# The causal row maximum: mask by TensorE, maximum over two heads at a time

## The edit

The mask of the 32 tiles that cross the diagonal is added in PSUM by one more matmul for each: identity (bfloat16) times a 128x128 causal tile, accumulated onto the last 128 columns of the score tile. Two heads of one tile go into two neighbouring banks that form one tensor, and VectorE takes the maximum over both in one `tensor_reduce` of 128 x 2 x n; there are 24 of these for a group where there were 48 operations. The custom operation and its accumulator read are gone. In the main loop both banks of the pair are written at positions with an even head, and TensorE waits until the pair before has been read; in the stage of group 0 there are two pairs of banks. The maxima of the left and the right half of the keys are kept apart and joined by one more small VectorE operation for each group.

```diff
--- before.py
+++ after.py
@@ -25,7 +25,8 @@
 NSTEP = len(STEPS)
 NPOS = NSTEP * GH
 
-MX_TILES = [(c, i, h) for c, tiles in ((0, (2, 3, 1, 0, 4, 5, 6, 7)), (1, (7, 6, 5, 4))) for i in tiles for h in range(GH)]
+HP = GH // 2
+MX_TILES = [(c, i, pair) for c, tiles in ((0, (2, 3, 1, 0, 4, 5, 6, 7)), (1, (7, 6, 5, 4))) for i in tiles for pair in range(HP)]
 NMX = len(MX_TILES)
 KEEP_STEPS = (3, 4, 6, 7)
 LT_UNITS = [(half, k) for half in (1, 0) for k in range(KT)]
@@ -71,7 +72,7 @@
     return first, (c + 1) * CH - first
 
 
-assert NMX == NPOS
+assert 2 * NMX == NPOS
 
 
 class Turn:
@@ -118,7 +119,7 @@
         ident = sb("ident", [P, P])
         identb = sb("identb", [P, P], BF16)
         one = sb("one", [1, 2])
-        causal = sb("causal", [P, CH], BF16)
+        causal = sb("causal", [P, P], BF16)
         wv = sb("wv", [P, 2, KT, E], F32R)
         wqk = sb("wqk", [P, 2, KT, SLOTS, P], F32R)
         bqk = sb("bqk", [P, SLOTS])
@@ -149,7 +150,8 @@
         vals_all = sb("vals", [P, NJ * PAIRS * GH * VSTEP + BLK - D - 1])
         vals = vals_all[:, 0:NJ * PAIRS * GH * VSTEP].rearrange("p (j t q d) -> p j t q d", j=NJ, t=PAIRS, q=GH)
         nothing = sb("nothing", [P, 19])
-        mx = sb("mx", [P, GH, NJ])
+        mx = sb("mx", [P, NC, GH, NJ])
+        mxx = sb("mxx", [P, GH * NJ])
         cs = sb("cs", [P, CPARTS, GH * NJ], BF16)
         ct = sb("ct", [CPARTS * GH * NJ, P], BF16)
         prob = sb("prob", [P, PR, GH, CH])
@@ -181,7 +183,9 @@
         dsc = o_rows[:, 0:E // BLK, :].rearrange("p n c -> p (n c)")
         wv_full = pair[:, 0, :, :].rearrange("p n c -> p (n c)").rearrange("p (k n) -> p k n", k=KT)
         z = (gated, th)
-        bank = [ctx.enter_context(nc.psum_tensor(f"bank{i}", [P, CH], F32)) for i in range(8)]
+        duo = [ctx.enter_context(nc.psum_tensor(f"duo{i}", [P, 2, CH], F32)) for i in range(2)]
+        bank = [duo[i // 2][:, i % 2, :] for i in range(4)]
+        bank += [ctx.enter_context(nc.psum_tensor(f"bank{i}", [P, CH], F32)) for i in range(4, 8)]
         scratch = nc.dram_tensor("qk_parts", (2, P, PARTS, T), BF16, kind="Internal").ap()
 
 
@@ -226,6 +230,7 @@
         q0_in, k0_in, qk1_in = ([sem(f"{n}_in{i}") for i in range(2)] for n in ("q0", "k0", "qk1"))
         v_done = sem("v_done")
         v_read = sem("v_read")
+        mx_set = sem("mx_set")
         mx_done = sem("mx_done")
         mx_read = sem("mx_read")
         cs_step = sem("cs_step")
@@ -441,7 +446,7 @@
             pool.wait_ge(pool_step, 2)
             nc.gpsimd.affine_select(out=ident[:, :], in_=ident[:, :], compare_op=ALU.not_equal, fill=1.0,
                                     base=0, pattern=[[-1, P]], channel_multiplier=1).then_inc(pool_step, 1)
-            nc.gpsimd.affine_select(out=causal[:, CH - P:CH], in_=causal[:, CH - P:CH], compare_op=ALU.is_ge, fill=LOWEST,
+            nc.gpsimd.affine_select(out=causal[:, :], in_=causal[:, :], compare_op=ALU.is_ge, fill=LOWEST,
                                     base=0, pattern=[[-1, P]], channel_multiplier=1).then_inc(consts, 1)
             pool.wait_ge(pool_step, 3)
             nc.gpsimd.tensor_copy(identb[:, :], ident[:, :]).then_inc(pool_step, 1)
@@ -648,20 +653,28 @@
                                               start=(k == 0 and n == 0), stop=(k == KT - 1 and n == len(SPLIT_TERMS) - 1))
             mm.then_inc(v_done, 1)
 
-        def mx_bank(m, first):
-
-            return bank[m % 4] if first else bank[BANK_MX + m % 2]
+        def mx_banks(m, first):
+
+            return duo[0 if first and m % 2 else 1]
 
         def pe_mx(pe, g, m, par, first=False):
 
-            c, i, h = MX_TILES[m]
+            c, i, pair = MX_TILES[m]
             n = min((i + 1) * P - c * CH, CH)
+            diag = (i + 1) * P <= (c + 1) * CH
+            dst = mx_banks(m, first)
             if not first:
-                pe.wait_ge(mx_read, count(NMX * g + m + 1))
-            elif m >= 4:
-                pe.wait_ge(mx_read, MXR0 + m - 4 + 1)
-            nc.tensor.matmul(mx_bank(m, first)[:, 0:n], qs[par][0:KROWS, h, i * P:(i + 1) * P],
-                             ks[par][0:KROWS, h, c * CH:c * CH + n], start=True, stop=True).then_inc(mx_done, 1)
+                pe.wait_ge(mx_read, count(NMX * g + m))
+            elif m >= 2:
+                pe.wait_ge(mx_read, m - 1)
+            for r in range(2):
+                mm = nc.tensor.matmul(dst[:, r, 0:n], qs[par][0:KROWS, 2 * pair + r, i * P:(i + 1) * P],
+                                      ks[par][0:KROWS, 2 * pair + r, c * CH:c * CH + n], start=True, stop=not diag,
+                                      skip_group_check=True)
+                if diag:
+                    mm = nc.tensor.matmul(dst[:, r, n - P:n], identb[:, :], causal[:, :], start=False, stop=True,
+                                          skip_group_check=True)
+            mm.then_inc(mx_done, 1)
 
         def pe_ct(pe, g):
             pe.wait_ge(cs_done, count(g + 1))
@@ -745,8 +758,8 @@
                         pe.wait_ge(exp_done, count(NPOS * g + i + 1))
                         nc.tensor.matmul(bank[BANK_ST + i % 2][:, 0:n], ks[par][:, h, j * P:(j + 1) * P],
                                          qs[par][:, h, first:first + n], start=True, stop=True).then_inc(st_done, 1)
-                        if not (last and s == SLOTS - 1):
-                            pe_mx(pe, g + 1, i, 1 - par)
+                        if not (last and s == SLOTS - 1) and h % 2 == 0:
+                            pe_mx(pe, g + 1, i // 2, 1 - par)
                         for n_f in GATED_AT[i]:
                             pe_gated(pe, b, s, n_f // GATED, n_f % GATED)
                     if k:
@@ -867,15 +880,15 @@
             pe.wait_ge(credit, 5)
             pe.wait_ge(q0_in[0], 16 * TERMS)
             pe.wait_ge(k0_in[0], 16 * TERMS)
-            for m in range(4 * GH):
+            for m in range(4 * HP):
                 pe_mx(pe, 0, m, 0, True)
             pe.wait_ge(qk1_in[0], 16 * 2 * TERMS)
-            for m in range(4 * GH, NMX):
+            for m in range(4 * HP, NMX):
                 pe_mx(pe, 0, m, 0, True)
             pe.wait_ge(setup_low, 8)
             pe.wait_ge(wd_low, 4)
             pe.wait_ge(ones_done, 1)
-            pe.wait_ge(mx_read, MXR0 + NMX)
+            pe.wait_ge(mx_read, NMX)
             pe.wait_ge(v_read, NJ)
             pe_ct(pe, 0)
             with pe.Fori(0, B - 1) as b:
@@ -952,29 +965,21 @@
                 op.then_inc(v_read, 1)
 
         def dve_mx(dve, g, m, first=False):
-            c, i, h = MX_TILES[m]
+            c, i, pair = MX_TILES[m]
             n = min((i + 1) * P - c * CH, CH)
-            src = mx_bank(m, first)[:, 0:n]
-            dst = mx[:, h, i:i + 1]
             dve.wait_ge(mx_done, count(NMX * g + m + 1))
-            if i * P < (c + 1) * CH:
-
-                if c:
-                    dve.wait_ge(mx_read, count(MXR0 + NMX * g + MX_TILES.index((0, i, h)) + 1))
-                dve.sem_inc(held_dve, 1)
-                nc.vector.tensor_tensor_reduce(src, src, causal[:, CH - n:CH], 1.0, dst if c else LOWEST,
-                                               ALU.add, ALU.max, dst).then_inc(mx_read, 1)
-            else:
-                nc.vector.tensor_reduce(dst, src, AX.X, ALU.max).then_inc(mx_read, 1)
+            nc.vector.tensor_reduce(mx[:, c, 2 * pair:2 * pair + 2, i], mx_banks(m, first)[:, :, 0:n], AX.X, ALU.max).then_inc(mx_read, 1)
 
         def dve_cs(dve, g):
 
-            dve.wait_ge(mx_read, count(MXR0 + NMX * (g + 1)))
+            dve.wait_ge(mx_read, count(NMX * (g + 1)))
             dve.wait_ge(ct_done, count(g))
-            flat = mx[:, :, :].rearrange("p h i -> p (h i)")
-            nc.vector.tensor_scalar(cs[:, 0, :], flat, -1.0, None, ALU.mult).then_inc(cs_step, 1)
-            dve.wait_ge(cs_step, count(g + 1))
-            nc.vector.scalar_tensor_tensor(out=cs[:, 1, :], in0=flat, scalar=-1.0, in1=cs[:, 0, :],
+            low, high = (mx[:, c, :, :].rearrange("p h i -> p (h i)") for c in range(NC))
+            nc.vector.tensor_tensor(mxx[:, :], low, high, ALU.max).then_inc(cs_step, 1)
+            dve.wait_ge(cs_step, count(2 * g + 1))
+            nc.vector.tensor_scalar(cs[:, 0, :], mxx[:, :], -1.0, None, ALU.mult).then_inc(cs_step, 1)
+            dve.wait_ge(cs_step, count(2 * g + 2))
+            nc.vector.scalar_tensor_tensor(out=cs[:, 1, :], in0=mxx[:, :], scalar=-1.0, in1=cs[:, 0, :],
                                            op0=ALU.mult, op1=ALU.subtract).then_inc(cs_done, 1)
 
         def dve_turn(dve, g, s, c):
@@ -1006,8 +1011,8 @@
                 for k in range(NSTEP):
                     for h in range(GH):
                         i = GH * k + h
-                        if not (last and s == SLOTS - 1):
-                            dve_mx(dve, g + 1, i)
+                        if not (last and s == SLOTS - 1) and h % 2 == 0:
+                            dve_mx(dve, g + 1, i // 2)
                         unit = k // 3
```

(5 more changed lines are left out.)

## The program it belongs to

```python
xn = _layernorm(x)                                   # x: (4, 1024, 256) float32
# attention: 16 heads of 16, rotary factors, causal
scores = jnp.einsum('bhtd,bhsd->bhts', q, k)
scores = jnp.where(causal[None, None], scores, jnp.float32(-jnp.inf))
attn = jax.nn.softmax(scores, axis=-1) * E ** (-0.5)
o = jnp.einsum('bhts,bhsd->bhtd', attn, v)
s = o.transpose(0, 2, 1, 3).reshape(B, T, E) @ w_proj + b_proj
# feed-forward with dequantized weights: h = silu(xn @ Wg.T) * (xn @ Wu.T); f = h @ Wd.T
return x + s * silu(f)
```

## Baseline

| | before |
|---|---|
| time, median of 3 runs (lowest to highest) | 975.27 us (974.75 to 975.87) |
| span of the profiled execution | 973.1 us |
| TensorE matmuls busy | 883.9 us, 91% |
| VectorE busy | 701.9 us, 72% |
| ScalarE busy | 508.1 us, 52% |
| chain that ended last | PE 71%, DVE 15%, issue 9% |
| score tiles for the maximum (L663), TensorE | 768 matmuls, 261.0 us |
| plain maximum (L968), VectorE | 256, 167.3 us |
| mask and maximum (L965), VectorE | 512, 137.9 + 124.7 us, and 72.7 us to read the accumulator |
| gating (L1016), VectorE | 64, mean 680 ns |

### Profiler output for the unedited kernel

One profiled execution on the slowest core, in us unless ns is written; L12 is line 12 of the kernel. 1 busy time (PEld: TensorE's weight loads), 2 busy tenths in 40 slices (PEclk: granted clock), 3 DMA queues, 4 the chain that ended last, 5 costly groups with the idle time before them and its releaser, 6 DMA issues.

```text
span 973.1 us, 19596 instructions
## 1 busy us (share of the span) xinstructions
PE 883.9 (91%) x5256; PEld 474.3 (49%) x5256; DVE 701.9 (72%) x1859; ACT 508.1 (52%) x1063; POOL 326.6 (34%) x351
## 2 busy tenths in 40 slices
PE   0677999999999899989999899999999999999996
PEld 0551445453638435453646535463545646453535
DVE  7878777858686786868586786858586886868424
ACT  0320666656462564747473374647475384746470
POOL 6230324523231522723332322714242323322233
PEclk9995899999999899999999899999999999999998
DMA  7241211121111211121111211211111111120001
GB/s 211 79 133 28 80 31 34 66 77 66 35 66 36 89 66 34 66 78 66 34 62 39 90 66 35 66 59 69 43 57 37 58 66 34 66 77 1 2 1 44
DMA packets 53427, 57.11 MB, mean 59 GB/s; under 512 B 10689, under 2 KB 50497, under 8 KB 53314
## 3 DMA queue, kind: packets, MB, share of 16 engines
q1 hardware_dynamic: 53314, 55.75, 17.9%
HBM read 38.68 MB, written 16.78 MB: 57 GB/s over the span
## 4 chain that ended last, share of the span: by engine, by line
PE 71%; DVE 15%; issue 9%; POOL 1%; DVEq 1%; ACT 1%; DMA 1%; POOLq 0%; SPq 0%; ACTq 0%
PE bank L721 15%; PE bank L687 13%; PE bank L663 12%; PE bank L746 12%; PE bank L699 9%; PE bank L638 5%; DVE mx L968 3%; PE bank L819 2%; DVE mx L965 2%; DVE bank L965 2%; DVE o_rows L986 1%; PE bank L647 1%; PE bank L631 1%; DVE stats L889 1%; DMA xin<-in_L_attn_x 1%
## 5 line engine op out<-in xcount | busy, mean ns | idle before, releaser
L544 ACT ACTIVATE prob<-bank 128x512 f32<-128x512 f32 (+3 forms) x768 | 362.4, 491 | 302.4 <-PE bank L746 290.7
L663 PE MATMUL bank<-ks,qs 96*128 96x512 bf16 (+3 forms) x768 | 261.0, 342 | 23.6 <-DVE mx L965 15.1
L746 PE MATMUL bank<-qs,ks 98*128 98x512 bf16 (+3 forms) x768 | 262.0, 341 | 3.6 <-DMA qs<-ct 3.2
L412 POOL TENSOR_SCALAR_AFFINE_SELECT prob<-prob 128x512 f32<-128x512 f32 x128 | 81.3, 635 | 458.1 <-ACT prob L544 458.1
L746 PEld LDWEIGHTS bank<-qs,ks 98*128 98x128 bf16 x768 | 75.0, 98 | 239.1 <-ACT prob L544 128.1
L968 DVE TENSOR_REDUCE mx<-bank 128x1 f32<-128x512 f32 x256 | 167.3, 683 | 28.8 <-PE bank L663 28.7
L687 PE MATMUL bank<-prob,vals 128*32 128x512 f32 (+3 forms) x1536 | 163.6, 498 | 0.6 <-POOL prob L412 0.6
L965 DVE CUSTOM_DVE_ANT_0 bank<-bank,causal,mx 128x512 f32<-128x512 f32 (+3 forms) x256 | 137.9, 556 | 32.6 <-PE bank L663 24.8
L965 DVE CUSTOM_DVE_ANT_0 bank<-bank,causal 128x384 f32<-128x384 f32 (+3 forms) x256 | 124.7, 504 | 34.6 <-PE bank L663 25.7
L663 PEld LDWEIGHTS bank<-ks,qs 96*128 96x128 bf16 x768 | 75.7, 99 | 76.0 <-DVE mx L965 49.1
L374 POOL TENSOR_TENSOR hid<-gated,hid 128x512 fp32r<-128x512 f32 x64 | 82.8, 1294 | 85.3 <-ACT hid L510 85.2
(11 more groups left out here) (103 smaller groups left out, 922.7 us busy)
## 6 DMA issues: line engine op xcount, KB each, us to landing
qk_parts<-qks SPq DMA_DIRECT2D x16, 768.0 KB, 3.3
qs<-qk_parts SPq DMA_DIRECT2D x192, 64.0 KB, 2.3
ks<-qk_parts SPq DMA_DIRECT2D x192, 64.0 KB, 2.3
xin<-in_L_attn_x SPq DMA_DIRECT2D x8, 1024.0 KB, 5.5
out_y<-xin SPq DMA_DIRECT2D x16, 256.0 KB, 2.2
prob<-in_L_ffn_gate_w SPq DMA_DIRECT2D x1, 1024.0 KB, 7.1
prob<-in_L_ffn_up_w SPq DMA_DIRECT2D x1, 1024.0 KB, 9.4
gacc<-in_L_ffn_down_w SPq DMA_DIRECT2D x1, 1024.0 KB, 4.8
```

Source lines behind the costliest of these rows:

```text
L412: nc.gpsimd.affine_select(out=own, in_=own, compare_op=ALU.is_ge, fill=0.0, base=0, pattern=[[0, GH], [1, P]], channel_multiplier=-1).then ...
L544: nc.scalar.activation(prob[:, k % PR, h, 0:n], bank[BANK_ST + i % 2][:, 0:n], ACT.Exp).then_inc(exp_done, 1)
L663: nc.tensor.matmul(mx_bank(m, first)[:, 0:n], qs[par][0:KROWS, h, i * P:(i + 1) * P], ks[par][0:KROWS, h, c * CH:c * CH + n], start=True, ...
L746: nc.tensor.matmul(bank[BANK_ST + i % 2][:, 0:n], ks[par][:, h, j * P:(j + 1) * P], qs[par][:, h, first:first + n], start=True, stop=True) ...
```

## Measured

The edit cost 6.4% of the run time.

The changed kernel takes 1039.58 us (1036.91 to 1041.93), the kernel before beside it 975.57 us: a ratio of 1.0643, 95% interval 1.0615 to 1.067. It is slower by 64 us.

What follows compares the result with a forecast made beforehand. The prediction took TensorE to set the pace in the main loop. From 975 us it added 38 for mask matmuls and 65 for pairs, less 3 for VectorE's relief: 1075, taken as 1070 us, range 1030 to 1100.

Steps and rivals of the forecast that it cites:

- every mask matmul is paid in full: Main loop, TensorE: 512 mask matmuls of 128 columns, 0.08 us apart, cost about 41 us, 38 of it in the loop.
- The pair comes back after about 1.45 us: Wide loop steps: TensorE has 0.92 us of other work between pairs, so stalls about 0.5 us in each of six.
- a transpose between the two pairs: Main loop, VectorE: a transpose of 0.7 us between the pairs adds straight to TensorE's stall, twice a group.
- waits that were already there: Main loop: about 1 us a group of existing stalls, taken off the pairs' 5 to 6 us a group.
- VectorE's lighter work: Fewer mask operations and accumulator reads give back some 3 us, only in the stage of group 0, which VectorE bounds.
- The strongest way to the other side: Main loop: mask matmuls fall into TensorE's waits on VectorE, lighter VectorE pays about 1 us a group: 960 us; faster 0.05.
- the pair term: Main loop: stalls from pairs of banks, 5 to 6 us a group less about 1 us existing, about 65 us.

## Looking back

### Why the prediction was right in its direction, and what it missed

The main cause of the 64 us: two heads' score tiles are written together into one pair of banks, which TensorE may write again only when VectorE has read both. With the pairs taken away and everything else kept, the kernel took 992.7 us where the change took 1039.6 us: 47 us (56 us when the same step is made without mask matmuls, 1009.4 against 953.0 us). The other part is the mask matmuls: 40 us with a bank for each head (992.7 against 953.0 us without them), 30 us with pairs (1039.6 against 1009.4 us). Against both stands 25 us that VectorE gives back by no longer masking (with neither pairs nor any mask of the row maximum the kernel took 953.0 us, and the kernel before beside it 977.7 us). -25 + 40 + 47 = 62 us leads from 977.7 to 1039.6 us by construction; 64 us were measured against the kernel before at 975.6 us. In either order the pairs cost more than the masks.

**TensorE sets the pace, and every mask matmul is paid in full (about 38 us in the loop, from 0.08 us each): the size held, its working only in part.** In the loop the 480 mask matmuls cost 37.9 us with a bank for each head, and 31.1 us with pairs. The trace of the change has a mask 0.22 us behind its tile and the next tile 0.06 us behind the mask, so the spacing alone is 29 us. The traces show the rest: with a bank for each head, a position takes 0.11 us longer with its mask than without (medians), and 0.06 us in step 3, where the score tile itself has only 128 columns. With pairs, the two masks of a pair add 0.17 us where no wait follows. So once for each position or pair a feed-forward matmul right behind a matmul of 128 columns costs about 0.05 us more than behind a wider one; why was not tested. Against that, some masks fall into waits: the first position of step 1 became 0.24 us shorter with them, and in step 11 and the group's end four masks added 0.05 us. That these pieces came near the forecast is in part luck. The Trainium skill (TensorE: Matmul & The Clock Gate, section "Back-to-back issue gap") gives about 81 ns as the sustained spacing of matmuls of 128 columns with their weight loads, and about 56 ns for the gap of a single one without that load. Here each mask has a weight load and the next tile starts 0.06 us behind it, so this trace does not agree with the first figure and lies at the second.

**The pair comes back after about 1.45 us and finds a gap of 0.92 us, so about 0.5 us is lost in a wide step: held, and the sum over a group was too large.** The trace has the wait at 0.57 us in a step of 512-column tiles whose first pair is read for 1.23 us. Such a step, the eighth of twelve, grew from 3.82 to 4.37 us on average. With only the maxima's read cut to half the columns, and every matmul kept, the wait went and the kernel took 964.7 us: it is the time of the read, and not the writing of two tiles in one go, that costs. But the forecast charged 65 us net for the pairs and they cost 47 us (49 us by the loop). Two terms were mis-sized. The forecast added a full 0.7 us twice a group for a transpose between the two pairs. VectorE runs that transpose after its first maximum has freed the banks, while TensorE writes the second pair, and the long gap follows: the step with the transpose (step 5) grew by 0.64 us with the pairs, the one without (step 7) by 0.55 us, so it cost 0.1 us there. And the forecast took only 1 us a group off for waits that were already there. Step 6 took 4.23 us before, 0.4 us more than step 7 with the same matmuls, and 4.37 us after, so it grew by only 0.14 us. Step 1 took 4.62 us before, for TensorE work of about 3.7 us (four positions of 0.16 + 0.22 + 0.24, one more feed-forward matmul of 0.24 and value products of 1.0), and 4.77 us after.

**VectorE's lighter work gives back only some 3 us, all in the stage of group 0: wrong, and the largest miss.** With VectorE's masking taken out and nothing put in its place the kernel took 953.0 us, 25 us below the kernel before. The loop gained 19.6 us, all in steps across the diagonal (13.59 to 12.88 us and 10.88 to 10.22 us in the two blocks; the plain steps stayed at 15.11 us). The hint was in the waits of the kernel before: in the loop alone the weight loads of the score tiles waited 38.2 us for the mask operations, 106 times. The forecast read one plain step, saw VectorE with time to spare, and carried that over to the masked steps, where the operation and its accumulator read stand 0.65 to 0.67 us apart (512 columns, one after another in the stage of group 0), with gating and transposes beside them in the loop. In the stage of group 0 nothing came back in the change: 29.2 us before and after, since a pair's maximum takes as long as its two tiles' and narrow pairs wait for their four matmuls. The granted clock of that stage was 0.59 before and 0.57 after, most of it at 1.2 GHz (in the changed kernel TensorE had waited 0.68 and 0.46 us for VectorE just before it fell), which lengthens these matmuls: a mask starts 0.40 us behind a tile of 512 columns there (84.68 to 85.08 us), and 0.22 us behind it at 2.4 GHz.

**The strongest way to the other side (the masks vanish in waits, VectorE pays 1 us a group): half of it happened.** VectorE paid 1.3 us a group; the masks did not vanish.

The forecast of 1070 us, from a sum of 1075, has the direction right and 1039.6 us inside its range of 1030 to 1100, near the lower end. The sum stood 35 us too high: 22 us is the missed relief (25 for 3) and 18 us the pair term (65 for 47), less 2 us for the masks (40 for 38), and less 3 us because these prices start from 977.7 us and the sum from 975. Both large misses point the same way, and none cancelled the other.

### What to carry to other kernels

Merging two reads of an accumulator into one saves little when the read is paid by the column; it makes the writer wait for both halves and turns two buffers into one. Before merging, lay the time until the buffer is free (write, start, read) beside the writer's other work in *each* gap, the shortest one above all, and see what else of the reader's work falls into it. And when an engine seems to have time to spare, price its relief in the steps where it has its heaviest operations, by the waits of the engine that binds, not in the step that is easiest to read.

### What the runs showed of the hardware that was not expected

One maximum over two banks of 512 columns took 1.18 us in a row of eight (9.42 us), two maxima over one bank each 1.21 us (9.66 us for sixteen): the merged instruction saves 0.03 us. The Trainium skill (VectorE: DVE Perf Modes, section "The perf-mode tier table") lists `tensor_reduce` at one speed only, whatever the type. Only float32 in PSUM ran here, where the time goes by the column: 1024 columns in 1.18 us, 512 in 0.60 us.

A matmul of 128 columns that adds onto the tile just written follows it without a gap: 0.22 us after a tile of 512 columns starts, the same distance as from a score product of 512 columns to the tile behind it (504.54 to 504.76 us in the kernel before).
